# Graph 0's mask on TensorE in key rows 0 and 1 only, folded bias on GpSimd, last one-hot behind the last exponential

## The edit

Row 0's scores now come before its mask on TensorE, row 1 keeps mask before scores, and rows 2 and 3 take the mask from ATM, as later rows do; GpSimd therefore makes all four of graph 0's mask rows ahead of `split`, and VectorE loads the signs of the first four heads first. The folded bias is a product and a tree of additions on GpSimd, summed over partitions by one product with ones on TensorE at step 20, and VectorE adds `fp_b` to it at step 21. The last of the four one-hots on ScalarE moves from step 30 to step 32, behind the last exponential.

```diff
@@ -64,7 +64,7 @@
     X1_AT = (24, 28, STEPS + 3)
     GATHER_AT = (26, 27, 29, 31)
 
-    ONEHOT_AT = (21, 23, 28, 30)
+    ONEHOT_AT = (21, 23, 28, STEPS)
 
     ctx = ExitStack()
     with ctx:
@@ -96,8 +96,9 @@
         fcT, fpw = fold_in[:, 0], fold_in[:, 1]
 
 
-        wfb = sb("wfb", [P, 2 * D])
-        wf, bf = wfb[:, 0:D], wfb[:, D:2 * D]
+        wf = sb("wf", [P, D])
+        bf = sb("bf", [P, D])
+        FB = sb("FB", [P, H, D])
         sgn = sb("sgn", [1, 2 * H], i32)
         fcqk = sb("fcqk", [P, 2 * H])
         gapmin = sb("gapmin", [P, 1])
@@ -215,6 +216,7 @@
         v_ones = sem("v_ones")
         fold_sb = sem("fold_sb")
         bias_sq = sem("bias_sq")
+        fcb_sum = sem("fcb_sum")
         fold_ps = sem("fold_ps")
         fold_sq = sem("fold_sq")
         norm_ps = sem("norm_ps")
@@ -702,11 +704,15 @@
                     if k >= 3:
 
                         pe.wait_ge(biased, k - 2)
-                    if g == 0:
-
-                        pe.wait_ge(zeros[0], j + 1)
-                        for e in range(2):
-                            mm(scores_of(k)[:, e, :], identb[:], ZB[0][:, j // 2, j % 2 * N:(j % 2 + 1) * N], True, False)
+                    if r == 1:
+                        zero_mask(r, k, True)
+
+            def zero_mask(r, k, first):
+
+                pe.wait_ge(zeros[0], r + 1)
+                for e in range(2):
+                    last = mm(scores_of(k)[:, e, :], identb[:], ZB[0][:, 0, r * N:(r + 1) * N], first, not first)
+                return last
 
             def scores_row(r):
                 g, j = row(r)
@@ -716,9 +722,12 @@
                 for c in range(HG):
                     k = 2 * r + c // 2
                     last = nc.tensor.matmul(scores_of(k)[:, c % 2, :], KF[32 * c:32 * c + 32, j * P:(j + 1) * P],
-                                            QM[g][32 * c:32 * c + 32, :], start=g > 0, stop=True, tile_position=(32 * c, 0))
-                    if c % 2:
+                                            QM[g][32 * c:32 * c + 32, :], start=r != 1, stop=r != 0, tile_position=(32 * c, 0))
+                    if c % 2 and r:
                         last.then_inc(scored, 1)
+                if r == 0:
+                    for k in range(2):
+                        zero_mask(r, k, False).then_inc(scored, 1)
 
             def values_row(r):
                 g, j = row(r)
@@ -861,7 +870,7 @@
 
                 pe.wait_ge(g_cols, p + 1)
                 for t in rows:
-                    last = mm(sum_bank[p][:, t * P:(t + 1) * P], GT[:, t * P:(t + 1) * P], wf, False, t == rows[-1])
+                    last = mm(sum_bank[p][:, t * P:(t + 1) * P], GT[:, t * P:(t + 1) * P], wf[:], False, t == rows[-1])
                 if half == PIECES[p][1][-1]:
                     last.then_inc(z_ps, 1)
 
@@ -878,8 +887,6 @@
                 mm(M_BANK[1 + half][:, 0:HALF], wkT, xT[0][:, columns(half)]).then_inc(k_ps, 1)
 
             pe.wait_ge(eye_bf, 1)
-            mask_row(0)
-
             pe.wait_ge(q_even, 1)
             scores_row(0)
             for r in range(ROWS_0):
@@ -919,11 +926,8 @@
                         mm(M_BANK[0][:, 0:D], fcT[:, h, :], fpw[:, h, :], h == 0, h == H - 1)
                 if r == 7:
                     for h in range(H):
-                        mm(M_BANK[0][:, 2 * D + 2 * h:2 * D + 2 * h + 2], fcT[:, h, :], qkcol)
-
-                    for h in range(H):
-                        mm(M_BANK[0][:, D:2 * D], fcbT[:, h:h + 1].to_broadcast([P, P]), fpw[:, h, :], h == 0, False)
-                    mm(M_BANK[0][:, D:2 * D], ident[:], fpb, False, True).then_inc(fold_ps, 1)
+                        last = mm(M_BANK[0][:, 2 * D + 2 * h:2 * D + 2 * h + 2], fcT[:, h, :], qkcol)
+                    last.then_inc(fold_ps, 1)
             for s in range(FIRST, SLOTS):
                 if s < STEPS - 1:
                     scores(s + 1)
@@ -934,6 +938,9 @@
                     values(q, (0, 1) if js == 1 else (2, 3))
                 if s == 20:
 
+
+                    pe.wait_ge(fcb_sum, 1)
+                    mm(M_BANK[2][:, D:2 * D], ones[:], FB[:, 0, :])
 
                     pe.wait_ge(fold_sq, 1)
                     mm(M_BANK[2][:, 0:4 * H], ones[:], nsq[:]).then_inc(norm_ps, 1)
@@ -1060,7 +1067,7 @@
                     act.wait_ge(fold_ps, 1)
                     nc.scalar.copy(fcqk[:].rearrange("p (a h) -> p a h", a=2),
                                    M_BANK[0][:, 2 * D:2 * D + 2 * H].rearrange("p (h a) -> p a h", a=2))
-                    nc.scalar.copy(wfb[:], M_BANK[0][:, 0:2 * D]).then_inc(fold_sb, 1)
+                    nc.scalar.copy(wf[:], M_BANK[0][:, 0:D]).then_inc(fold_sb, 1)
                 if s in ONEHOT_AT:
                     b, half = divmod(ONEHOT_AT.index(s), 2)
 
@@ -1183,7 +1190,7 @@
             def bias_row(k):
                 r, p = divmod(k, 2)
                 g, j = row(r)
-                if g and p == 0:
+                if r > 1 and p == 0:
 
                     dve.wait_ge(masked[0], j + 1)
                 if r >= NT and p == 0:
@@ -1193,7 +1200,7 @@
                 dve.wait_ge(scored, k + 1)
                 for e in range(2):
                     h = HEADS[g * HG + 2 * p + e]
-                    edges = (ATM[0][:, bass.ds(signs[h] + j * N, N)] if g else RAW[0][:, j // 2, j % 2 * N:(j % 2 + 1) * N])
+                    edges = ATM[0][:, bass.ds(signs[h] + j * N, N)] if r > 1 else RAW[0][:, 0, j * N:(j + 1) * N]
                     last = nc.vector.scalar_tensor_tensor(TE[k % RING][:, e * N:(e + 1) * N], edges, we[:, h:h + 1],
                                                           scores_of(k)[:, e, :], ALU.mult, ALU.add)
                 last.then_inc(biased, 1)
@@ -1311,7 +1318,7 @@
             dve.wait_ge(early_ld, 16)
             nc.vector.tensor_scalar(sgn[0:1, 0:H], we[0:1, :], 0.0, float(2 * NT * HALF), ALU.is_lt, ALU.mult)
             dve.drain()
-            for c in range(HG, H):
+            for c in range(HG):
                 load_signs(c)
 
             dve.wait_ge(head_masks, 1)
@@ -1319,7 +1326,7 @@
             nc.vector.tensor_scalar(QM[0][:], M_BANK[0], pmask[:, 0:1], None, ALU.mult).then_inc(q_even, 1)
             for j in range(TH_):
                 zero_edges(0, 0, j * N, N)
-            for c in range(HG):
+            for c in range(HG, H):
                 load_signs(c)
             for k in range(FIRST):
                 bias_row(k)
@@ -1340,7 +1347,8 @@
                 if s == 21:
 
                     dve.wait_ge(norm_ps, 1)
-                    nc.vector.tensor_copy(nsq[:], M_BANK[2][:, 0:4 * H]).then_inc(norm_sb, 1)
+                    nc.vector.tensor_copy(nsq[:], M_BANK[2][:, 0:4 * H])
+                    nc.vector.tensor_tensor(bf[:], M_BANK[2][:, D:2 * D], fpb, ALU.add).then_inc(norm_sb, 1)
                 for r in range(len(ROWS)):
                     if r < 3 and s == NORMALISE_AT[r]:
                         normalise(r, range(G))
@@ -1427,6 +1435,19 @@
                     last = G_.tensor_tensor(NM[:, layer, tiles_], NM[:, layer, tiles_], RS[:, layer, tiles_], ALU.mult)
                 last.then_inc(done, 1)
 
+            def fold_bias():
+
+
+                pool.wait_ge(fpw_ld, 16)
+                pool.wait_ge(late_ld, 16)
+                G_.tensor_tensor(FB[:], fpw, fcbT.rearrange("p (h o) -> p h o", o=1).to_broadcast([P, H, D]), ALU.mult)
+                heads = H
+                while heads > 1:
+                    heads //= 2
+                    pool.drain()
+                    last = G_.tensor_tensor(FB[:, 0:heads, :], FB[:, 0:heads, :], FB[:, heads:2 * heads, :], ALU.add)
+                last.then_inc(fcb_sum, 1)
+
             def first_deviations(r):
 
                 pool.wait_ge(y_mv, r + 1)
@@ -1442,20 +1463,19 @@
                 rows = tiles_of(half)
 
                 pool.wait_ge(x1_sb, r + 1)
-                pool.wait_ge(fold_sb, 1)
-                G_.tensor_tensor(XB[b][:, rows, :], X1[b][:, rows, :], bf.rearrange("p (o d) -> p o d", o=1)
+                pool.wait_ge(norm_sb, 1)
+                G_.tensor_tensor(XB[b][:, rows, :], X1[b][:, rows, :], bf[:].rearrange("p (o d) -> p o d", o=1)
                                  .to_broadcast([P, TH_, D]), ALU.add).then_inc(x1_bf, 1)
                 G_.tensor_scalar(flat3(XH[b][:, rows, :]), flat3(X1[b][:, rows, :]), 2.0, 1.0, ALU.mult,
                                  ALU.add).then_inc(x1_half, 1)
 
-            masks_row(0)
-            masks_row(1)
+            for j in range(NT):
+                masks_row(j)
             split(0)
             split(1)
-            masks_row(2)
-            masks_row(3)
             masks_half(0)
             masks_half(1)
+            fold_bias()
 
             pool.wait_ge(fold_sb, 1)
             for a in range(2):
```

## The program it belongs to

```python
# layer 0: edge-biased attention, 16 columns a head
q, k, v = heads(x @ W_q.T), heads(x @ W_k.T), heads(x @ W_v.T)
scores = q @ k^T / sqrt(16) + adj * W_e[h]
scores = where(adj != 0, scores, -inf)
y = merge(softmax(scores) @ v) @ W_o.T
x = layernorm(x + y)
# layer 1: 8 heads of 128 columns
fp = heads(x @ fc_w + fc_b)
masked = leaky_relu(q(fp) + k(fp)^T + (1 - adj) * -1e9, 0.01)
out = merge(softmax(masked) @ fp) @ fp_w + fp_b + x
x = layernorm(x + sigmoid(out))
```

## The kernel as it stood

| | before |
|---|---|
| time, median of 3 runs | 97.47 us (97.46 to 98.38) |
| the profiled execution: its time, its span | 97.81 us, 95.9 us |
| spans of the 8 cores | 93.3 to 95.9 us |
| mean granted TensorE clock of the 8 cores | 0.933 to 0.966 |
| busy: TensorE, VectorE, ScalarE, GpSimd | 75.5, 68.2, 54.3, 53.0 us |

### Profiler output for the unedited kernel

One profiled execution on the slowest core, in us unless ns is written; L12 is line 12 of the kernel. 1 busy time (PEld: TensorE's weight loads), 2 busy tenths in 40 slices (PEclk: granted clock), 3 DMA queues, 4 the chain that ended last, 5 costly groups with the idle time before them and its releaser, 6 DMA issues.

```text
span 95.9 us, 1627 instructions; the slowest of 8 cores (93.3 to 95.9 us)
## 1 busy us (share of the span) xinstructions
PE 75.5 (79%) x540; PEld 42.1 (44%) x540; DVE 68.2 (71%) x154; ACT 54.3 (57%) x78; POOL 53.0 (55%) x71
## 2 busy tenths in 40 slices
PE   5996499997984999998779539999688798995000
PEld 5952053131421535956436322656343566773000
DVE  3614698749999999838999998156943378699520
ACT  6023077994496754647969859640993941233600
POOL 6506920899999993020499754275086054345800
PEclk9999999999999999999999975589999999999855
DMA  2989999977953999100000000000000000000062
GB/s 48 272 156 291 354 280 308 280 277 242 330 156 98 253 222 324 38 0 0 0 0 0 0 0 10 3 0 0 0 0 0 7 3 0 0 0 0 0 170 70
DMA packets 6284, 10.06 MB, mean 105 GB/s; under 512 B 384, under 2 KB 3840, under 8 KB 6272
## 3 DMA queue, kind: packets, MB, share of 16 engines
q1 hardware_dynamic: 5744, 9.65, 34.4%
q10 hardware_dynamic: 528, 0.26, 1.0%
HBM read 7.81 MB, written 2.10 MB: 103 GB/s over the span
## 4 chain that ended last, share of the span: by engine, by line
PE 33%; DVE 22%; issue 17%; POOL 9%; DVEq 6%; POOLq 4%; ACT 3%
PE shared L596 9%; PE scores L596 8%; DVE TE L1197 8%; DVE TE L1219 6%; PE scores L718 6%; PE outputs L731 5%; DVEq L1309 4%; PE outputs L766 4%; POOL RAW L1415 2%; DVE MX L1228 2%; POOLq L1426 2%; POOL RS L1422 2%; DVE pmask L1304 2%; DVE ZB L1180 2%; POOL ATM L1446 2%
## 5 line engine op out<-in xcount | busy, mean ns | idle before, releaser
L1044 ACT ACTIVATE TE<-TE 128x1024 f32<-128x1024 f32 (+1 forms) x33 | 33.5, 1032 | 17.6 <-DVE TE L1197 10.6
L1219 DVE SCALAR_TENSOR_TENSOR TE<-ATM,early_in,scores 128x1024 f32<-128x1024 f32 (+1 forms) x17 | 20.3, 1210 | 6.8 <-PE scores L596 6.8
L1383 POOL TENSOR_TENSOR ATM<-RAW,ZB 128x512 f32<-128x512 f32 (+1 forms) x12 | 18.5, 1578 | 4.1 <-DVE ZB L1180 4.1
L1197 DVE SCALAR_TENSOR_TENSOR TE<-RAW,early_in,scores 128x512 f32<-128x512 f32 x16 | 11.0, 742 | 4.5 <-PE scores L718 4.5
L596 PE MATMUL scores<-QK 96*128 96x256 bf16 x64 | 10.6, 291 | 2.4 <-DVE TE L1219 2.4
L1197 DVE SCALAR_TENSOR_TENSOR TE<-ATM,early_in,scores 128x512 f32<-128x512 f32 x16 | 11.0, 735 | 0.2 <-PE scores L718 0.2
L718 PE MATMUL scores<-QM,KF 32*128 32x512 f32 x64 | 9.1, 638 | 2.2 <-DVE TE L1197 2.2
L766 PE MATMUL outputs<-TE,V 128*32 128x256 f32 x128 | 9.8, 438 | 0.0
L596 PEld LDWEIGHTS scores<-QK 96*128 96x128 bf16 x64 | 6.0, 103 | 7.2 <-DVE TE L1219 4.1
L596 PE MATMUL scores<-RAW,X 128*128 128x256 f32 (+1 forms) x24 | 8.1, 459 | 1.2 <-ACT X L1076 1.2
L731 PE MATMUL outputs<-TE,V 128*32 128x512 f32 x64 | 8.5, 605 | 0.0
(11 more groups left out here) (144 smaller groups left out, 120.2 us busy)
## 6 DMA issues: line engine op xcount, KB each, us to landing
A<-adj SPq DMA_DIRECT2D x2, 1024.0 KB, 12.3
RAW<-adjT SPq DMA_DIRECT2D x3, 512.0 KB, 12.4
QK<-qk_parts SPq DMA_DIRECT2D x4, 384.0 KB, 5.1
fold_in<-folds SPq DMA_DIRECT2D x2, 512.0 KB, 10.9
qk_parts<-SPL SPq DMA_DIRECT2D x2, 384.0 KB, 2.7
late_in<-late SPq DMA_DIRECT2D x1, 582.0 KB, 8.1
RAW<-adjT SPq DMA_DIRECT2D x2, 256.0 KB, 5.2
qk_parts<-SPL SPq DMA_DIRECT2D x2, 256.0 KB, 3.2
```

Source lines behind the costliest of these rows:

```text
L1044: nc.scalar.activation(TE[s % RING][:, e * n:(e + 1) * n], TE[s % RING][:, e * n:(e + 1) * n], ACT.Exp).then_inc(exped, 1)
L1197: last = nc.vector.scalar_tensor_tensor(TE[k % RING][:, e * N:(e + 1) * N], edges, we[:, h:h + 1], scores_of(k)[:, e, :], ALU.mult, ALU.add)
L1219: nc.vector.scalar_tensor_tensor(TE[k % RING][:, e * n:(e + 1) * n], ATM[1][:, bass.ds(signs[h] + half * NT * HALF + e * n, n)], we[:, h:h ...
L1383: last = G_.tensor_tensor(ATM[b][:, to:to + n], RAW[b][:, half, a:a + n], ZB[b][:, half, a:a + n], op)
```

## Expected

VectorE's biased-score steps were taken to pace the kernel, with time lost waiting for TensorE or, at the end, ScalarE. Gains 2.2 + 2.0 + 1.4 = 5.6 us, less 0.4 us, gave 92.3 us, range 90.7 to 95.2.

## Timing with the edit

Run time went down by 4.2%.

| | before | after |
|---|---|---|
| time, median | 97.73 us (97.46 to 98.38, 4 runs) | 94.4 us (93.38 to 99.45, 4 runs) |
| ratio to before | | 0.958, 95% interval 0.947 to 0.969 |
| the profiled execution: its time, its span | 97.81 us, 95.9 us | 99.45 us, 97.7 us |
| spans of the 8 cores in it | 93.3 to 95.9 us | 90.4 to 97.7 us |

The kernel is 4.2% faster by this ratio, which rests on those runs of each kernel (94.09 and 93.38 us for after) that did not fall into a slower state in which one die lags or the whole run is over 1.5% above the fastest. The profiled execution of after is its slowest one, so its page (core 1, span 97.7 us) must not be read as the typical core. What it is good for is the spread: four cores end at 90.4 to 91.3 us, four, two on each die, at 93.2 to 97.7 us.

A forecast was written before the change was run, and what follows sets the result against it.

The forecast's parts named there:

- The folded bias: Before graph 1's scores: 16 products taking 2.03 us leave TensorE, one returns at step 20 in free time; gain 2.0 us.
- GpSimd's product and additions: Folded bias on GpSimd: about 5 us of work, forecast to fit before GpSimd's next input arrives.
- The last one-hot: At the end: it waits 1.67 us and runs 1.15 us ahead of the last exponential; about 1.4 us won.
- The masks: Graph 0's rows 2 and 3: mask products of 1.04 us a row leave TensorE, GpSimd makes the masks; gain 2.2 us.
- Both waits should close: VectorE's idle times of 1.03 and 1.37 us in graph 0's rows 2 and 3 were to vanish, 2.2 us.
- Row 0's order: Graph 0's row 0: a few tenths of a us less, since VectorE's register loads hide most.
- I expect them to land before graph 1's first step: Stacked operands slip with the split by some 1.5 us, yet were expected before graph 1's first step.
- The granted clock: Its fall behind TensorE idle time may move; 0.4 us off with new waits. Rival: lower in rows 4 to 7, 99 us.

## Looking back

### Why the prediction came out as it did

The forecast was 92.3 us with a range of 90.7 to 95.2 us, from three gains of 2.2, 2.0 and 1.4 us less 0.4 us. Measured were 94.4 us, within the range and 2.1 us above the likeliest value. The main cause of the measured gain is two of the three parts, the folded bias and the last one-hot: with these two alone the kernel took 0.971 of the time before (interval 0.960 to 0.982), and the complete change took 0.970 (0.958 to 0.982) on the same chip. The third part, the masks, brought no gain in the time of the slowest core that could be measured. That the time lies in the range is in part the width of the range: the largest of the three terms did not arrive in the metric.

- **The folded bias, forecast 2.0 us: right.** The 16 products held TensorE for 2.03 us ahead of scores for which VectorE idled 2.10 us. After, the idle time is zero on cores that do not wait for something else; with the bias put back on TensorE the same 2.10 us returned, and the kernel took 0.977 of the time before (0.970 to 0.985), where the complete change took 0.958 on one chip and 0.970 on another. VectorE's added sum at step 21 costs 0.2 us of it (from one step's start to the next 2.07 us instead of 1.87). GpSimd's product and additions took 4.8 us (33.90 to 38.68 us) and were done 2.2 us before its next input, as forecast.
- **The last one-hot, forecast 1.4 us: right in mechanism, somewhat small.** With it put back ahead of the last exponential, a core with full clock needed 1.6 us more from step 20 to its end.
- **The masks, forecast 2.2 us: too large.** "Both waits should close" did not hold: VectorE's waits before rows 2 and 3 fell from 1.03 and 1.37 us to 0.35 and 0.82 us (before row 2 to nothing on half of the cores, before row 3 to 0.82 to 0.84 us on all), and VectorE's mask of graph 1, next to it in the list, grew from 0.83 to 1.40 us. From the first step of graph 0 to the first of graph 1 that core (core 5) took 27.70 us instead of 28.72: 1.0 us, not 2.2, and four cores won only 0.4 to 0.6 us. When row 3 was read unmasked at a fixed address, without waiting for GpSimd's mask, VectorE's wait before it fell to 0.22 us. Which of the two holds the other 0.6 us is not shown. Row 0's order, put at a few tenths, brought some 0.8 us with the order of the signs: with the masks of rows 2 and 3 back on TensorE and that order kept, the median core reached graph 1 at 38.8 us, against 39.6 us where row 0's and the signs' order were also as before.
- **"I expect them to land before graph 1's first step": this step failed, and it is what mattered.** "Them" are the stacked operands, the parts of queries and keys that GpSimd splits off, written to HBM and read back. The split of queries and keys started 1.6 us later (18.26 us for 16.64 us), and two transfers in a row, 4.7 us for the write and 7.0 us for the read on the slowest core, follow it. Before, these operands, the stack, had landed on all eight cores when TensorE wanted it. After, four cores waited 1.1 to 2.0 us; measured again, three waited 0.5 to 1.2 us; two waited in the kernel with the bias back on TensorE (1.1 and 1.6 us) and two in the one with the one-hot put back (0.2 and 1.2 us). That is 11 of 32 cores in the four kernels that make all four masks ahead of the split. No core of 24 waited in the three profiled kernels in which GpSimd splits before it masks rows 2 and 3: the kernel before, the one with masks on TensorE again, and the one with bias and one-hot alone. Since VectorE's rows had become faster, the operands were also wanted sooner, so the margin shrank from both sides.
- **The granted clock, for which 0.4 us was set aside with the new waits: right in kind, too small on some cores.** On three of the four cores that waited, the clock fell from 2.4 to 1.2 GHz behind the wait, and the 16 small products that follow took up to 3.57 us instead of 1.95. The Trainium skill, "TensorE: Matmul & The Clock Gate", section "What's actually happening", says that the gate passes the full clock only after recent activity of TensorE; this trace agrees for these three cores. The waits do not explain all falls. In the four kernels with the late split the clock was low between 35 and 47 us on 7 of the 11 cores that waited and on 2 of the 21 that did not; in the three kernels with the early split it fell, at about 40 us, on 3 of 24 cores with no such wait in front. These counts tie most falls to the wait, but no run shows it alone; what made the clock fall on the others stays open, but for the case that follows.
- **GpSimd in VectorE's way.** The mask that grew to 1.40 us started while a subtraction of GpSimd ran (21.48 to 22.64 us), and ended 0.54 us behind that. In the kernel before it started 0.28 us before a GpSimd instruction ended (22.83 for 23.11 us) and ended 0.55 us behind that one, so it took 0.83 us. Where it met only the last 0.03 us of one, with row 3 unmasked, it took 0.69 us. The Trainium skill, "SBUF — State Buffer", section "Who interferes with whom", says that VectorE in its two-port mode and GpSimd lock each other out for a whole instruction. The durations agree with that; no run isolated it. It can cost more than this: the second such mask started inside a longer GpSimd instruction (2.1 us each) on one core of the complete change, measured again. It took 1.90 us instead of 0.68, TensorE waited 2.32 us behind it, its clock fell, and that core reached step 20 last of its run (48.1 us, the quickest 43.95) without any wait for the stack.

How the loss of the cores that wait divides can be read from VectorE's time between the first step of graph 1 and step 20: 5.95 us on cores without a wait in the complete change. Waits with the clock kept cost little more than their own length: 1.9 us for a wait of 1.7 and 1.2 us for one of 1.0, and 1.3 us for one of 1.1 where the bias was back on TensorE. Where the clock fell behind the wait, the loss was 4.1, 4.2 and 5.9 us for waits of 1.1, 1.3 and 2.0 us, so that 2.8 to 4.0 us of it goes with the lower clock. With the clock low for a shorter time it was 1.5 and 2.9 us for waits of 0.5 and 1.2. What stays open is a run that removes the wait alone. The one meant for it, row 3 unmasked with an earlier split, moved the steps earlier as well: ratio 0.965 (0.956 to 0.973), seven cores without a wait, but a fall of the clock on two of them and on the one that waited.

### What to carry to other kernels

Work moved to an engine that looks idle must be followed to what that engine hands over next: here 1.6 us of masks ahead of a split became a wait of up to 2.0 us behind two transfers of 4.7 and 7.0 us, and it hit 11 of 32 cores. With eight cores and the slowest as metric, margins count on the worst core: list the same event on every core before and after, as the median core gained 1.3 us where the last one lost 2 to 4. A wait of a paced engine closes only as far as the next limit, so take the smaller of the wait and what its list would still hold when the cause is gone.

### What was not expected of the hardware

- One program, one run, eight cores: the reads of the stack took up to 9.2 us to land on one core (TensorE could start at 37.61 us) and up to 7.1 us on another (it started at 35.28 us, without a wait).
- Before row 3 VectorE waited 0.82 us when it read its operand at an address from a register and had to see GpSimd's mask done, and 0.22 us without both. Before rows 2 and 6, read in the same way, it started 0.23 us behind the end of TensorE's scores, and 0.03 to 0.04 us behind it where row 3 was read at a fixed address. Nothing shows when steps follow each other: two instructions to the step took 1.36 us in either form.
- One VectorE instruction, the mask of half of graph 1, took 0.68 to 2.03 us, and in the rows looked at it ended 0.54 or 0.55 us behind the GpSimd instruction that ran when it started. On the three cores with 1.90 us and more TensorE's clock fell within 5 us of its start.
- A single low-clock stretch is dear in this kernel: on the slowest core of the complete change TensorE ran at half clock from about 39 to 49 us (mean 0.54 from 40 to 50 us) and VectorE reached step 20 at 50.3 us, 6.3 us behind the quickest core.
